# Cross-attention with routed experts on one core: two blocks of code become one, and the tile loop is written out

### What does this kernel compute?

```python
x = x + xattn(layernorm(x), ctx)      # 32 batches, 112 tokens of 256 floats; ctx 375 x 192 per batch
h = layernorm(x)                      # 3584 tokens
scores = sigmoid(h @ gate_w.T + lb_bias)          # 8 experts
topw, topi = top_k(scores, 2); topw = topw / (topw.sum(-1) + 1e-8)
for e in range(8):
    m = topi == e
    wmean = (topw * m).sum() / max(m.sum(), 1)    # one mean weight for each expert
    y = (silu(h @ gate[e].T) * (h @ up[e].T)) @ down[e].T
    out = out + where(m.any(-1), y * wmean, 0)
x = x + out + (silu(h @ sgate.T) * (h @ sup.T)) @ sdown.T     # shared expert, inner width 256
```

### Which lines change?

- There is one block of code, without the barrier between attention and shared expert. All tiles of SBUF are placed by hand, with those of the later stages over those of the earlier ones; PSUM banks are shared the same way.
- Five blocks of the shared expert instead of four come ahead of the tiles. They run as half blocks in the attention's steps 31 to 40; their lower parts are computed on GpSimd instead of VectorE, and the routing of the last two groups is moved in the steps.
- The tile steps are written out on every engine; the pipeline has five steps instead of four.
- The experts' mean weight is no longer in the down weights; it scales each tile's output on ScalarE, in two instructions a pair instead of one.
- `expert_rows` is ordered by token, then batch, so that a block's fetch reads four consecutive rows at once, and there are six fetch buffers instead of two.
- The token rows to be sent lie in a ring of 16 buffers.

```diff
-            block2 = two.enter_context(nc.Block())
-            FIRST = 4
+        FIRST = 5
+        FETCHES = 6
+        STEPS = 31
+        RING = 16
...
+        def half(i):
+            k = i - STEPS
+            return divmod(k, SHARED) if 0 <= k < SHARED * FIRST else None
...
             def step(i):
...
+                if half(i):
+                    n, u = half(i)
+                    gate_up(n, u)
+                    if u == 1 and n > 0:
+                        down(n - 1)
+                if i == STEPS + SHARED * FIRST + 1:
+                    down(FIRST - 1)
...
-                with eng.Fori(0, turns) as r:
-                    for i in range(first, first + 4):
-                        step(i, r)
+            for i in range(PAIRS + 4):
+                table = tile_step(i, table)
...
-                        nc.scalar.activation(YO[:, p % 2, :, :].rearrange("p k d -> p (k d)"), u_ps[:, p % 2, :],
-                                             ACT.Copy).then_inc(ty_ready, 1)
+                    for k in range(2):
+                        nc.scalar.activation(YO[:, p % 2, k, :], u_ps[p % 2][:, k * D:(k + 1) * D], ACT.Copy,
+                                             scale=WMT[:, 2 * p + k:2 * p + k + 1]).then_inc(ty_ready, 1)
...
-                back = expert_rows.rearrange("(w b t) d -> t w b d", w=2, t=T)
+            back = expert_rows.rearrange("(w t b) d -> t w b d", w=2, t=T)
...
             def fetch(n):
-                    reach(sp, added, n - 1, r, 2)
+                need(sp, added, n - FETCHES + 1)
+                for w in range(2):
+                    sp.dma_start(BACK[n % FETCHES][:, w, :, :], back[:, w, GROUP * n:GROUP * (n + 1), :])\
+                        .then_inc(returned[n % FETCHES], 16)
...
+            for n in range(FETCHES):
+                fetch(n)
+            for n in range(NB):
+                store(n)
+                if n + FETCHES < NB:
+                    fetch(n + FETCHES)
```

More of the change, by code:

```diff
@@ L57, in attention_and_experts @@
     CHUNK = gate_up_t.shape[1] // CHUNKS
[L58 removed]
+    RING = 16
+    PAIRS = NT // 2
+    FIELD = 4
+    GATE_UP = DT * 2 * 128
+    FIRST = 5
+    FETCHES = 6
+    WEIGHTS_IN = 30
+    FROM, UPTO = 16512, 229344
+    STEPS = 31
+    LAST = 43
+    assert T * GROUP == BLOCK and KP * KT == K and B == 32
     x_rows = x.rearrange("b t d -> t b d")
@@ L65, in attention_and_experts, with over, sb, ps @@
     with top:
-        def sb(name, shape, dt=F32, where=top):
-            return where.enter_context(nc.sbuf_tensor(name, shape, dt))
+        where = {}
+        free = [FROM]
+        def over(other, name, shape, dt=F32, skip=0):
+            where[name] = where[other] + skip
+            size = math.prod(shape[1:]) * (2 if dt is BF16 else 4)
+            return nc.alloc_sbuf_tensor_at(name, shape, dt, offset=where[name]), where[name] + size
+        def sb(name, shape, dt=F32):
+            where[""] = free[0]
+            tensor, end = over("", name, shape, dt)
+            free[0] = -(-end // 32) * 32
+            assert free[0] <= UPTO
+            return tensor
+        def ps(name, shape):
+            return top.enter_context(nc.psum_tensor(name, shape, F32))
         def sem(name):
             return top.enter_context(nc.semaphore(name))
+        def need(eng, s, n):
+            if n > 0:
+                eng.wait_ge(s, n)
+        def valid(b):
+            return 0 <= b < B
+        def pair(p):
+            return 0 <= p < PAIRS
         X = sb("x_sb", [T, B, D])
@@ new lines, in attention_and_experts @@
+        WDH = sb("down_hi", [128, SHARED, D], F32R)
+        WDL = sb("down_lo", [128, SHARED, D], F32R)
+        XSH = sb("xn_hi", [128, 2, DT, BLOCK], F32R)
+        XSL = sb("xn_lo", [128, 2, DT, BLOCK], F32R)
+        HH = sb("hidden_hi", [128, 2, BLOCK], F32R)
+        PART = sb("totals_parts", [T, 2, E])
+        TOT = sb("totals", [128, 2, E])
+        CNT = sb("counts", [128, E])
+        INV = sb("counts_inv", [128, E])
+        WM = sb("mean_weight", [128, E])
+        TC = sb("tile_counts", [128, E])
@@ new lines, in attention_and_experts @@
+        TF = sb("tile_first", [128, E])
+        TE = sb("tile_end", [128, E])
+        FL = sb("full_start", [128, E])
+        TROW = sb("tile_row", [128, NT], I32)
+        TAB = sb("tile_table", [128, PAIRS + 4], I32)
+        DEST = sb("row_to", [128, 4, 2], I32)
+        SECOND = sb("is_second", [128, 2, 2])
+        DESTF = sb("row_to_f", [128, 2, 2])
+        PK = sb("tile_units", [128, PAIRS])
+        TABF = sb("tile_table_f", [128, PAIRS + 4])
+        WQT, _ = over("xn_t", "wq_t_sb", [128, DT, D])
@@ new lines, in attention_and_experts @@
+        HF, end = over("g2_sb", "hidden", [128, 2, BLOCK])
+        assert end <= where["g1_scaled"]
+        HL = [over("context_t", "hidden_lo", [128, BLOCK], F32R)[0], over("vo_sb", "hidden_lo1", [128, BLOCK], F32R)[0]]
+        EXPERT = E * D
+        WDE, end = over("ctx_raw", "down_experts", [128, E, D])
+        assert end + 12 * NT <= where["ctx_norm"]
+        MINE, SKIP, WMT = (over("down_experts", name, [128, NT], skip=4 * EXPERT + 4 * a * NT)[0]
+                           for a, name in enumerate(("tile_mine", "tile_skip", "tile_weight")))
@@ new lines, in attention_and_experts @@
+        WDEH, _ = over("x_norm", "down_experts_hi", [128, E, D], F32R)
+        WDEL, end = over("x_norm", "down_experts_lo", [128, E, D], F32R, 4 * EXPERT)
+        assert end <= where["probs_t"]
+        TH, end = over("probs_t", "tile_hidden", [TILE, 2, 2, TILE])
+        assert end <= where["context_t"]
+        TSG, _ = over("xn_t", "tile_silu", [128, 2, 2, TILE])
+        XT, _ = over("ctx_norm", "tile", [TILE, 4, 2, SW])
+        XTH, _ = over("send", "tile_t_hi", [128, 2, 4 * TILE], F32R)
@@ new lines, in attention_and_experts @@
+        XTL, _ = over("send", "tile_t_lo", [128, 2, 4 * TILE], F32R, 32 * TILE)
+        YO, _ = over("send", "tile_out", [TILE, 2, 2, D], skip=64 * TILE)
+        THH, _ = over("send", "tile_hidden_t_hi", [128, 2, 2 * TILE], F32R, 96 * TILE)
+        THL, end = over("send", "tile_hidden_t_lo", [128, 2, 2 * TILE], F32R, 112 * TILE)
+        assert end <= where["send"] + 4 * RING * SW
+        step = 4 * NT * E
+        HAS, end = over("ctx_norm", "has_tile", [128, E, NK])
+        TCB, _ = over("ctx_norm", "tiles_before", [128, E, E], skip=end - where["ctx_norm"])
@@ new lines, in attention_and_experts @@
+        PAST, _ = over("ctx_norm", "past", [128, NT, E])
+        A1, _ = over("ctx_norm", "of_tile1", [128, NT, E])
+        A2, _ = over("ctx_norm", "of_tile2", [128, NT, E], skip=step)
+        A3, _ = over("ctx_norm", "of_tile3", [128, NT, E], skip=2 * step)
+        OH, _ = over("ctx_norm", "one_hot", [128, NT, E], skip=3 * step)
+        TX, OVER, ROWF = (over("ctx_norm", name, [128, NT], skip=4 * step + 4 * a * NT)[0]
+                          for a, name in enumerate(("tile_expert", "tile_over", "tile_row_f")))
@@ new lines, in attention_and_experts @@
+        assert where["tile_row_f"] + 4 * NT <= where["x_norm"]
+        BACK = [over(*b)[0] for b in
+                (("ctx_raw", "back0", [T, 2, GROUP, D]), ("ctx_norm", "back1", [T, 2, GROUP, D]),
+                 ("send", "back2", [T, 2, GROUP, D]), ("send", "back3", [T, 2, GROUP, D], F32, 8 * GROUP * D),
+                 ("x_norm", "back4", [T, 2, GROUP, D]), ("x_norm", "back5", [T, 2, GROUP, D], F32, 8 * GROUP * D))]
+        x2t_ps = ps("x2t_ps", [128, 2, 512])
+        s_ps = ps("s_ps", [128, 512])
@@ new lines, in attention_and_experts @@
+        x_first = sem("x_first")
+        x_rest = sem("x_rest")
+        raw_full = [sem(f"raw_full{j}") for j in range(4)]
+        stage_full = [sem(f"stage_full{j}") for j in range(2)]
+        shared_full = sem("shared_full")
+        down_full = sem("down_full")
+        zeroed = sem("zeroed")
+        sent = [sem(f"sent{j}") for j in range(RING)]
+        made = sem("made_by_pool")
+        cleared = sem("cleared")
+        vec_made = sem("made_by_vector")
+        bias_done = sem("bias_done")
@@ L134, in attention_and_experts @@
         off_done = sem("off_done")
+        rows_ready = sem("rows_ready")
         off_ready = sem("off_ready")
[L136 to L153, removed]
@@ L182, in attention_and_experts @@
[L182 to L207, removed]
@@ L209, in place @@
[L209 to L237, removed]
@@ new lines, in attention_and_experts @@
+        choosing = sem("choosing")
+        slot_ready = sem("slot_ready")
+        returned_row = sem("returned_row")
+        part_ready = sem("part_ready")
+        tot_done = sem("tot_done")
+        tot_ready = sem("tot_ready")
+        mean_chain = sem("mean_chain")
+        mean_ready = sem("mean_ready")
+        plan = sem("plan")
+        table_ready = sem("table_ready")
+        dhi_ready = sem("dhi_ready")
+        dlo_ready = sem("dlo_ready")
+        xhi_ready = sem("xhi_ready")
+        xlo_ready = sem("xlo_ready")
```

(146 more changed lines are left out.)

2000 lines of the change are left out of this document (899 added, 1101 removed).

### What did one profiled run look like?

The page is one execution under the profiler, slowest core; times in us unless marked ns, Lnnn a source line. Parts: engine busy times, 40 slices in busy tenths (PEclk is TensorE's granted clock), DMA queues, the critical chain, the costliest instruction groups (busy, mean ns, idle before and its releaser), DMA issues. The chain is left out here.

```text
span 508.9 us, 10247 instructions
## 1 busy us (share of the span) xinstructions
PE 398.3 (78%) x2626; PEld 345.9 (68%) x2627; DVE 276.1 (54%) x1084; ACT 217.1 (43%) x500; POOL 255.3 (50%) x292
## 2 busy tenths in 40 slices
PE   0778999989898999898419945988888888876663
PEld 0656778878677778777318835877777887666653
DVE  1445666667777766658329894434443444325542
ACT  0135677655555555644223241444444444342210
POOL 1346666433777766667711740144554444444442
PEclk9989999999999999999559996998999889888896
DMA  8973332111222222111230222244443434238884
GB/s 196 238 205 108 119 112 81 47 47 47 84 83 80 73 70 72 35 46 57 73 131 14 82 76 64 65 145 121 121 130 119 132 122 125 69 97 223 228 224 113
DMA packets 40331, 54.35 MB, mean 107 GB/s; under 512 B 5822, under 2 KB 31169, under 8 KB 40162
## 3 DMA queue, kind: packets, MB, share of 16 engines
q1 hardware_dynamic: 32658, 38.36, 27.6%
q0 software_dynamic: 6144, 14.75, 8.8%
q10 hardware_dynamic: 1488, 0.75, 0.5%
HBM read 34.37 MB, written 20.51 MB: 108 GB/s over the span
## 5 line engine op out<-in xcount | busy, mean ns | idle before, releaser
L1023 POOL DMA_INDIRECT expert_rows<-returned,row_to x64 | 62.3, 973 | 90.2 <-ACT returned L1091 54.0
L440 POOL TENSOR_SCALAR ctx_norm<-ctx_raw,rstd,minus_mean_rstd 125x192 f32<-125x192 f32 x96 | 47.0, 501 | 48.6 <-issue 38.2
L434 POOL TENSOR_TENSOR rstd<-var_eps,minus_half 128x5 f32<-128x5 f32 x39 | 46.5, 1193 | 33.4 <-DVE var_eps L508 33.0
L98 POOL DMA_INDIRECT token_rows<-send,send_rows x48 | 47.4, 987 | 13.4 <-issue 11.2
L719 PE MATMUL s_ps<-ctx_norm_t,q_t 97*112 97x375 f32 x128 | 45.9, 480 | 2.2 <-ACT probs L623 1.2
L600 ACT ACTIVATE ctx_norm_t<-x2t_ps 97x750 f32<-97x750 f32 x32 | 25.5, 796 | 40.9 <-PE x2t_ps L729 36.9
L1407 PE MATMUL g_ps<-gate_up_hi,tile_t_hi 128*128 x128 | 41.5, 324 | 1.3 <-DVE tile_t_lo L1170 1.3
L772 PE MATMUL ct_ps<-probs_t,ctx_norm 125*97 125x112 f32 x384 | 42.1, 259 | 0.0
L772 PEld LDWEIGHTS ct_ps<-probs_t,ctx_norm 125*97 125x97 f32 x384 | 39.1, 164 | 0.0
L1170 DVE TENSOR_TENSOR tile_t_lo<-d_ps,tile_t_hi 128x512 fp32r<-128x512 f32 x32 | 22.1, 691 | 31.0 <-ACT tile_t_hi L1073 26.8
L1407 PE MATMUL g_ps<-gate_up_hi,tile_t_lo 128*128 x128 | 38.6, 301 | 0.0
(11 more groups left out here) (205 smaller groups left out, 1152.8 us busy)
## 6 DMA issues: line engine op xcount, KB each, us to landing
ctx_raw<-in_ctx_in SPq DMA_DIRECT2D x32, 281.2 KB
returned<-token_rows SPq DMA_DIRECT2D x64, 129.0 KB
returned<-expert_rows SPq DMA_DIRECT2D x16, 448.0 KB, 6.4
out<-x_sb SPq DMA_DIRECT2D x8, 448.0 KB, 3.4
x_sb<-in_x SPq DMA_DIRECT2D x1, 3136.0 KB, 28.1
stage<-in_gate_up_t SPq DMA_DIRECT2D x8, 320.0 KB, 3.2
token_rows<-send_last SPq DMA_DIRECT2D x8, 129.0 KB, 3.9
down<-in_down_t SPq DMA_DIRECT2D x1, 1024.0 KB, 4.9
```

What stands on the lines that cost most here:

```text
L98: nc.gpsimd.indirect_dma_start(token_rows, bass.IndirectOffsetOnAxis(ap=SLOT[:, b, k:k + 1], axis=0), rows[0:T, at, :], None, bounds_check ...
L434: nc.gpsimd.tensor_tensor(RS[:, j, :], VE[:, j, :], HALF[:, :], ALU.pow).then_inc(rstd_ready, 1)
L440: nc.gpsimd.tensor_scalar(X2N[:, (i + 3) % 4, t, 0:DC], RAW[:, (i + 3) % 4, t, :], RS[0:KP, j, t:t + 1], NM[0:KP, j, t:t + 1], ALU.mult, A ...
L1023: nc.gpsimd.indirect_dma_start(expert_rows, bass.IndirectOffsetOnAxis(ap=DEST[:, p % 4, k:k + 1], axis=0), YO[:, p % 2, k, :], None, bound ...
```

### What were the times without the change?

| what | value |
|---|---|
| time, median of 3 runs (lowest to highest) | 510.08 us (509.64 to 512.44) |
| profiled execution, its own time | 510.85 us |
| its span | 508.9 us |
| mean granted TensorE clock | 0.919 of full speed |
| busy: TensorE / VectorE / GpSimd / ScalarE | 398.3 / 276.1 / 255.3 / 217.1 us |

### Faster or slower?

The kernel now needs 3.1% more time.

The kernel became slower: 525.62 us (524.13 to 530.80, 10 runs) against 509.87 us (507.27 to 512.44, 10 runs), a ratio of 1.0314 with an interval of 1.0281 to 1.0348. The profiled execution took 526.40 us; its span is 524.6 us at a granted clock of 0.921, against 508.9 us and 0.919.

The account below looks back on a forecast made before the run. Three stages were taken to matter: the seam, the 32 tile pairs and the nearly DMA-bound return. 300 + 114 + 47 = 461 us of span, 463 with the launch, plus 4 for the clock: 467 us, range 450 to 486.

Parts of the forecast that it names:

- 32 pairs with fill and drain take 114 us: Tiles: 32 written-out pairs at 3.2 us are 102 us, plus 12 us to fill and drain; 25 us less than before.
- the 4 us for the clock: Whole kernel: 4 us added to the 463 us sum for a lower clock under denser matmuls.
- Tiles begin near 300 us, 15 us earlier: Seam: without the barrier, blocks started in step 31 fill TensorE's gaps; first tile near 300 us instead of 314.97.
- The first two terms: Seam: TensorE does four shared-expert blocks in about 31 us and the old tail in about 18 us.
- The prediction's rival: Slower, chance 0.03: half blocks delay routing until 318 us, straight code starves at over 4.3 us a pair; 516 us.
- Which I take for the loop's branch: Tiles: an unnamed stall of about 3.4 us per loop turn of four pairs, taken for the branch; written-out code avoids it.
- The even 3.2 us a pair: Tiles: old written-out transposes follow each other every 3.23 and 3.10 us, so all 32 pairs would run at 3.2 us.
- Nearly DMA-bound: Return: 11.0 MB need at most 41 us; with first landing and last store 47 us instead of 55.

### Why was the prediction wrong?

The prediction was 467 us, 450 to 486; the kernel took 525.62. It made four steps: the tiles start at 300 us of the span, 32 pairs with fill and drain take 114 us, the return takes 47 us, and 6 us are added for the launch and the clock. Measured in the span: 338.4, 133.5 and 52.7 us. So the tiles' start is 38.4 us off (13.0 of them at the kernel's start, 25.4 in the seam, from the attention's last scores to the first tile), the tiles 19.5 and the return 5.7; the 4 us for the clock were too many.

**The main cause of the slowdown is the start, and the prediction has no term for it.** The change issues four small constants on SyncE's queue behind the four context loads, and counts them in the wait that TensorE and VectorE begin with. TensorE's first matmul waits until 24.6 us instead of 11.6, and the attention, as long as before (197.6 against 197.7 us from the first to the last scores), is 13.0 us late from end to end. With these constants on a wait of their own the kernel took 515.75 us instead of 525.62. Of the 15.7 us by which the span grew, this removes 11.2. It would have been more, but the load of x, issued behind the constants too, then held VectorE up for 4.6 us. The counter and the order of the loads stood in the new code; the prediction read the stages that the change was about, and not those that it touched besides.

**"Tiles begin near 300 us, 15 us earlier" failed at the seam even without the late start, and this is the largest part of the miss.** The step was that half blocks of the shared expert would fill TensorE's gaps in the attention's last steps, and that from about 230 us four blocks (31 us), the attention's tail (18 us) and the plan of the tiles (12 us) would do. The first two terms are near what TensorE was busy in the old seam (55.0 us), not near the time of a chain in which it waits for VectorE and ScalarE. The seam grew from 85.9 to 96.4 us, with TensorE busy for 64.2. With the same blocks moved behind the routing it took 99.9 us: 41.3 us for the attention's end with the routing, and 58.5 us for the five blocks with the plan under them. Interleaving therefore hides 3.5 us, no more. While the blocks run between the steps, the steps themselves come later: the plan's tile table is written 86.0 us after the last scores, 56.1 us with the blocks behind. Before the change, with the barrier, it was 71.3 us. The fifth block isn't to blame: with four blocks ahead the seam takes 96.1 us.

The prediction's rival, a kernel that ends slower, had the half blocks hold up the routing until 318 us and the written-out pairs run at over 4.3 us each for want of instructions. The first came near: the last rows are placed at 314 us (the late start has its part in it), and at 286 us with the blocks behind the routing. The second didn't come: the pairs' transposes are 3.5 us apart as a mean, and 3.0 us in the same written-out code with plain stores, so a want of instructions is not seen.

**"Which I take for the loop's branch" was wrong, and it carried most of the expected gain.** In the old kernel ScalarE waits seven times, for 2.0 to 3.5 us, on a releaser that the trace doesn't name, and not once in each turn of the loop. The last of the seven (start us, us, engine, line, operation, the wait before it in brackets) lies in step 30, counted from 0, and the loop ends with step 29; so the trace of the kernel before already had such a stall in written-out code:

```profile
435.45 0.38 ACT L1084 ACTIVATE returned<-g_ps 128x256 f32<-128x256 f32 x1 [3.30 <-remote]
```

Written out, the tiles show the same stalls, every second pair. They belong to the indirect stores by which GpSimd scatters the tiles' outputs: with plain stores to consecutive rows in their place, which leave out the placing, the tiles take 111.1 us instead of 133.5 and the kernel 503.52 us instead of 525.62; in the old kernel, loop and all, the same edit gives 115.7 instead of 138.7 us, and 485.41 us instead of 510.79. The change's other work on the tiles, the written-out loop among it, was worth 5 us. The even 3.2 us a pair that the prediction took from the old kernel held for three transposes that no hold stands between, the first of them still the loop's own, and not for written-out steps as such: after the change, all written out, they are 3.3 to 4.3 us apart between 360 and 379 us. That the run with plain stores took 111.1 us for the tiles, near the 114 forecast, doesn't bear the step out: the forecast was for a kernel with the scatter.

**"Nearly DMA-bound", 47 us for the return, was mis-sized.** It took 52.7 us, 2.5 less than before. The fetches left the path: the DMA engines are at 0.9 or more for two slices and then at 0.4. What took their place are the last three blocks of the shared expert and the additions of the returned rows, which share VectorE and GpSimd. With the additions put behind all blocks the blocks end 15 us earlier, but the last two fetches then wait for buffers, and the kernel took 527.70 us. The fifth block ahead helps here: with four the return took 62.8 us.

**The clock.** The 4 us added for a lower clock under denser matmuls were not needed: it is 0.921 of full speed over the span against 0.919. In the tiles it is 0.96 against 0.93, and 0.98 with plain stores, where the matmuls are densest (TensorE busy for 104.9 of 111.1 us). It fell in the return, 0.73 against 0.84, where TensorE now waits for VectorE between blocks (25.6 us busy of 52.7) and most of its 256-column products take 415 ns; the shortest such products of the kernel take 274.

So the gains that the change does have, about 5 us in the tiles and 10 us of a block moved out of the return, of which 2.5 us are left there, are smaller than what it loses at the start and in the seam.

**What is not settled.** That the indirect stores make TensorE's completions arrive late is shown by taking them away in two kernels; how they do it is not. What makes the seam longer than before is not settled either. One unnamed wait of 4.6 us lies on its chain while GpSimd scatters token rows, and one of 5.1 us when the blocks stand behind the routing; but with the constants on a wait of their own there is none on the seam's chain, and the seam takes 96.1 us all the same. Whether the mean weight's new place or the fetch of four consecutive rows is worth anything was not run by itself.

### What carries over to other kernels?

Read a diff for what it adds to the first wait: a small transfer behind large ones on the same queue, counted in the counter that everything starts with, delays the whole kernel until it lands. Here a counter of its own gave back 11 of 13 us; the load that stood behind it in the queue still came late. A stall that the profile puts down to something unnamed is no evidence for the mechanism that happens to be nearby: look when the producer ended and when the waiter went on, at which instruction's first use the stalls begin, and whether they stop where the suspected mechanism does. Putting independent work between the steps of a chain only pays where the steps leave the engine idle and nobody waits for their end; here it moved the plan, on which the next stage waits, back by 30 us.

### What did the runs show of the hardware?

- Beside indirect stores from GpSimd (128 rows of 1 KB each, 0.98 us on the engine) completions of TensorE reached ScalarE late, 3.2 us in the wait that was followed, in every second pair of tiles. Nine of twelve such waits ended 0.7 to 1.0 us behind the last of four scatters in a row. In the first pairs, before the first scatter, there is none of it; with plain stores (0.54 us on the engine) none either. With plain stores the kernels took 22 and 25 us less.
- VectorE's subtraction of two SBUF operands, 128x448, takes 0.62 us alone and 2.23 us beside GpSimd's addition of two SBUF operands (timeline of VectorE at two times, and of GpSimd at the second):

```profile
329.39 0.62 DVE L712 TENSOR_TENSOR hidden_lo<-hidden,hidden_hi 128x448 fp32r<-128x448 f32 x1
...
498.49 2.23 DVE L712 TENSOR_TENSOR hidden_lo<-hidden,hidden_hi 128x448 fp32r<-128x448 f32 x1
```

```profile
497.73 2.50 POOL L578 TENSOR_TENSOR back<-back 112x1024 f32<-112x1024 f32 x1 [1.92 <-DMA back<-expert_rows]
```

  The Trainium skill, page "GPSIMD Engine Reference", section "8. Key points", states that GpSimd shares its SBUF interfaces with VectorE and contends with VectorE's instructions that have two SBUF inputs. The trace agrees, and gives the size for this pair of instructions, a factor of 3.6. In the return this lies on the chain, twice.
- A DMA of a 128x1 constant, issued at 12.6 us on SyncE's queue behind four loads of 281 KB each, landed at 24.6 us. The issue right behind those four loads took 3.78 us on SyncE, the next three 0.59 to 0.87 us; in the kernel before the issue in that place, of the load of x, took 3.95 us.
